# One phase for all that follows the recurrence: norms by chunks, shared expert beside routing, experts fed by slot

## What was changed

The seven phases behind the recurrence become one, `tail`, written without loops, so that all engines run through one list with semaphores between them.

- Attention output: `xT` and `x` are loaded in four wide pieces, `o` tile by tile into four buffers. The result is added for four tiles at once. After every 16 tiles (a chunk) both norms are made for the chunk while the next chunk's tiles are worked on. The second norm's variance comes from the first's. Gain and bias of `h` are applied by ScalarE when it copies the turned `h`.
- The normed rows without gain and bias go to a new buffer `nd`.
- Then come 23 jobs: nine shared-expert groups of four tiles, the seven routed experts, and the other seven shared groups. Routing runs on VectorE between the first nine jobs' products.
- Which token and gate a slot has is found by a product on TensorE: `a_hot` marks the row (0 to 127) of a token's slot, `b_hot` the slot's row of 128 times the token's number and times its gate, summed over 128 pairs of a tile and a choice.
- By these numbers GpSimd gathers each of the 21 rows of slots from `nd` straight into the chip, and scatters the gated results to `zd`, which has a row for each token and choice and was zeroed in the first phase.
- In the last seven jobs the routed part is read back in eight pieces, added, normed and stored.

```diff
@@ scratch
-        "xe": dram("xe", (ROWS, D)),
-        "ye": dram("ye", (ROWS, D)),
+        "nd": dram("nd", (N_TOK, D)),
+        "zd": dram("zd", (2 * N_TOK, D)),
@@ token_scalars, sync: one of 16 groups
                 sp.dma_start(s["xT"][:, bass.ds(i * T, T)], x_t[parity][:, :]).then_inc(xt_stored, 16)
+                sp.dma_start(s["zd"].rearrange("(b p r) d -> b p (r d)", b=B, p=P)[i], zeros[:, :]).then_inc(z_cleared, 16)
@@ build
-            phase(nc, a, s, after_attention, w)
-            phase(nc, a, s, norms, w)
-        w["hT"] = sb("hT", [P, N_TOK])
-        phase(nc, a, s, routing, w)
-        phase(nc, a, s, dispatch_and_shared, w)
-        phase(nc, a, s, experts, w)
-        phase(nc, a, s, gather, w)
-        phase(nc, a, s, last_norm, w, out)
+        phase(nc, a, s, tail, nq, out)
@@ tail: sizes and order of the jobs
+        Q, E8, KO, KF, RT = 4, 8, H * DK // P, FF // P, CAPP // P
+        CHUNKS = 4
+        CT, GROUPS, SLOTS = TILES // CHUNKS, TILES // Q, E_R * RT
+        PIECES, PT, HT = 8, TILES // 4, TILES // 8
+        O_BUFS = 4
+        JOBS = [("shared", g) for g in range(9)] + [("routed", e) for e in range(E_R)] + [("shared", g) for g in range(9, GROUPS)]
@@ tail: GpSimd
+            for c in range(CHUNKS):
+                po.wait_ge(n_ready, c + 1)
+                part = slice(CT * c, CT * (c + 1))
+                po.dma_start(s["nd"].rearrange("(t p) d -> p t d", p=P)[:, part, :], n_s[c % 2][:, :, :]).then_inc(n_stored[c % 2], 16)
+            po.wait_ge(slots_ready, 3)
+            for p in range(2):
+                po.wait_ge(n_stored[p], 16 * (CHUNKS // 2))
+            for i in range(SLOTS):
+                po.indirect_dma_start(x_e[:, i, :], None, s["nd"][:, :],
+                                      bass.IndirectOffsetOnAxis(ap=source[:, i:i + 1], axis=0),
+                                      bounds_check=N_TOK - 1, oob_is_err=False).then_inc(x_got[i // RT], 16)
+            for e in range(E_R):
+                po.wait_ge(y_copied, e + 1)
+                for t in range(RT):
+                    i = e * RT + t
+                    po.indirect_dma_start(s["zd"][:, :], bass.IndirectOffsetOnAxis(ap=target[:, i:i + 1], axis=0),
+                                          y_e[e % 2][:, t, :], None, bounds_check=2 * N_TOK - 1, oob_is_err=False).then_inc(scattered[e % 2], 16)
@@ tail: TensorE
+            def up(j, k):
...
+                m = j * KF + k
+                if m > 1:
+                    pe.wait_ge(product, m - 1)
...
+                pe.matmul(p_up[k % 2][:, 0:n], wa[:, P * k:P * k + P], x, start=True, stop=True).then_inc(up_done, 1)
+                pe.matmul(p_gate[k % 2][:, 0:n], wb[:, P * k:P * k + P], x, start=True, stop=True).then_inc(gate_up, 1)
+            def gather_slots(i):
+                pe.wait_ge(hot_ready, i + 1)
...
+                for t in range(PT):
+                    last = pe.matmul(p_slot[0:2 * 32, 0:P], b_hot[i % 2][:, t, :], a_hot[i % 2][:, t, :],
+                                     start=i == 0 and t == 0, stop=i == PIECES - 1 and t == PT - 1)
+                last.then_inc(hot_used, 1)
+            for t in range(TILES + 2):
+                if t < TILES:
+                    gate(t)
+                if 1 <= t <= TILES:
+                    turn(t - 1)
+                if t > 1:
+                    project(t - 2)
...
+                for c in range(CHUNKS - 1):
+                    since = t - CT * (c + 1) - 10
+                    if since in (0, 2, 4, 6):
+                        turn_h(Q * c + since // 2)
+                    if since in (1, 3, 5, 7):
+                        score(Q * c + since // 2)
...
+            for j in range(FIRST_ROUTED, len(JOBS)):
+                up(j, 0)
+                if j > FIRST_ROUTED:
+                    down(j - 1)
+                up(j, 1)
+                if FIRST_ROUTED <= j < LAST_ROUTED:
+                    turn_x(j - FIRST_ROUTED + 1)
+                up(j, 2)
+                up(j, 3)
+            down(len(JOBS) - 1)
@@ tail: ScalarE
+            def roots(dst, src, value, done):
+                act.wait_ge(*value)
+                own.did(act.activation(dst, src, ACT.Ln))
+                act.wait_ge(act_own, own.value())
+                act.activation(dst, dst, ACT.Exp, scale=-0.5).then_inc(done, 1)
...
+            for t in range(TILES + 1):
...
+                if t < TILES:
+                    sigmoid(t)
+                if t:
+                    copy(t - 1)
+                for c in range(CHUNKS - 1):
+                    since = t - CT * (c + 1)
+                    if since == 4:
+                        chunk_roots(c)
+                    if since in (10, 12, 14, 16):
+                        copy_h(Q * c + (since - 10) // 2)
@@ tail: VectorE
+            def make_hot(i):
+                c, tiles = i // 4, slice(PT * (i % 4), PT * (i % 4) + PT)
+                if i > 1:
+                    ve.wait_ge(hot_used, i - 1)
+                wide = lambda x, n: x[:, tiles].unsqueeze(2).broadcast_to([P, PT, n])
+                along = lambda n: iota[:, 0:n].unsqueeze(1).broadcast_to([P, PT, n])
+                first, second = b_hot[i % 2][:, :, 0:SLOTS], b_hot[i % 2][:, :, 32:32 + SLOTS]
+                own.did(ve.tensor_tensor(a_hot[i % 2][:, :, :], wide(row[c], P), along(P), ALU.is_equal))
+                step(ve.tensor_tensor(first, wide(col[c], SLOTS), along(SLOTS), ALU.is_equal))
+                step(ve.tensor_tensor(second, first, wide(gate_of[c], SLOTS), ALU.mult))
+                ve.tensor_tensor(first, first, token[:, c, tiles].unsqueeze(2).broadcast_to([P, PT, SLOTS]), ALU.mult).then_inc(hot_ready, 1)
...
+            for t in range(TILES):
+                apply_gate(t)
+                if t >= 6 and t % Q == 2:
+                    add(t // Q - 1)
+                if t > CT and t % CT == 2:
+                    ask_first(t // CT - 1)
+                if t > CT and t % CT == 3:
+                    ask_second(t // CT - 1)
+                if t > CT and t % CT == 4:
+                    scale_rows(slice(CT * (t // CT - 1), CT * (t // CT)))
+                if t > CT and t % CT == 5:
+                    give_rows(t // CT - 1)
+            add(GROUPS - 1)
+            ask_first(CHUNKS - 1)
+            ask_second(CHUNKS - 1)
+            scale_rows(slice(CT * (CHUNKS - 1), TILES))
+            give_rows(CHUNKS - 1)
...
+            for j in range(LAST_ROUTED + 1, len(JOBS)):
+                piece = j - LAST_ROUTED - 1
+                multiply(j, 0)
+                if piece:
+                    finish(piece - 1)
+                multiply(j, 1)
+                if piece:
+                    add_routed(piece)
+                multiply(j, 2)
+                if piece:
+                    ask_last(piece)
+                multiply(j, 3)
+                take(j)
...
+            for k in range(len(JOBS) - LAST_ROUTED - 1, PIECES):
+                finish(k - 1)
+                add_routed(k)
+                ask_last(k)
+            finish(PIECES - 1)
```

More of the change, by code:

```diff
@@ L1458, in sem @@
         def sem(name):
-            return signal(nc, s, "aa_" + name)
+            return signal(nc, s, "tl_" + name)
         def two(name):
             return [sem(name + "0"), sem(name + "1")]
[L1464 to L1469, removed]
@@ new lines, in tail @@
+        ones, token = sb("ones", [P, P]), sb("token", [P, 2, TILES])
+        wg, wo, wr = sb("wg", [P, H * DK]), sb("wo", [P, KO, D]), sb("wr", [P, E_R])
+        gain, bias = sb("gain", [P, 1]), sb("bias", [P, 1])
+        w1s, w3s, w2s = sb("w1s", [P, FF]), sb("w3s", [P, FF]), sb("w2s", [P, KF, D])
+        w1, w3 = ([sb(f"{n}{p}", [P, FF]) for p in range(2)] for n in ("w1", "w3"))
+        w2 = [sb(f"w2{p}", [P, KF, D]) for p in range(2)]
+        shared_space = sb("shared_space", [P, 5120])
@@ new lines, in tail @@
+        running = [sb(f"running{c}", [P, E8, TILES]) for c in range(2)]
+        best, expert, gate_of = ([sb(f"{n}{c}", [P, TILES]) for c in range(2)] for n in ("best", "expert", "gate_of"))
+        odds, den, keep, high = (sb(n, [P, TILES]) for n in ("odds", "den", "keep", "high"))
+        row, col = ([sb(f"{n}{c}", [P, TILES]) for c in range(2)] for n in ("row", "col"))
+        a_hot = [sb(f"a_hot{p}", [P, PT, P]) for p in range(2)]
+        b_hot = [sb(f"b_hot{p}", [P, PT, 2 * 32]) for p in range(2)]
@@ L1523, in _ @@
[L1523 to L1562, removed]
@@ new lines, in _, with load_expert @@
+            for t in range(O_BUFS, TILES):
+                load_o(t)
+                if t % CT == 8 and t // CT + 1 < CHUNKS:
+                    load_wide(t // CT + 1)
+                    load_x(t // CT + 1)
+            def load_expert(e):
+                p = e % 2
+                sp.dma_start(w1[p][:, :], a["W1"][e]).then_inc(ex_loaded[p], 16)
+                sp.dma_start(w3[p][:, :], a["W3"][e]).then_inc(ex_loaded[p], 16)
```

(229 more changed lines are left out.)

786 lines of the change are left out of this document (294 added, 492 removed).

## The program it belongs to

```python
# attention: o (b, t, 8 heads x 64) from the recurrence, then
o = o * sigmoid(x @ Wg)
x1 = layernorm(x + o @ Wo)                       # no gain or bias
# experts
h = layernorm(x1) * ln_g + ln_b
logits = h @ Wr                                  # 7 experts
top_vals, top_idx = top_k(logits, 2)
gates = softmax(top_vals)
pos = place of (choice, token) in its expert's list, first choices first
keep = pos < CAPACITY                            # 366
xe[expert, pos] = h[token]                       # where keep
ye = (silu(xe @ W1) * (xe @ W3)) @ W2            # per expert, 128 -> 512 -> 128
routed[token] = sum over its 2 choices of ye[expert, pos] * gate * keep
shared = (silu(h @ W1s) * (h @ W3s)) @ W2s
out = layernorm(x1 + routed + shared)            # no gain or bias
```

## Baseline

| | |
|---|---|
| time, median of 3 | 7591.2 us |
| profiled execution's own time | 7585.73 us |
| its span | 7583.9 us |
| TensorE matmul busy | 5343.7 us (70%) |
| VectorE busy | 6004.5 us (79%) |
| ScalarE busy | 2239.9 us (30%) |
| GpSimd busy | 2913.1 us (38%) |

### Profiler output for the unedited kernel

The page is one execution under the profiler, slowest core; times in us unless marked ns, Lnnn a source line. Parts: engine busy times, 40 slices in busy tenths (PEclk is TensorE's granted clock), DMA queues, the critical chain, the costliest instruction groups (busy, mean ns, idle before and its releaser), DMA issues. The chain is left out here.

```text
span 7583.9 us, 394517 instructions
## 1 busy us (share of the span) xinstructions
PE 5343.7 (70%) x157557; PEld 3912.7 (52%) x157557; DVE 6004.5 (79%) x8206; ACT 2239.9 (30%) x4511; POOL 2913.1 (38%) x1841
## 2 busy tenths in 40 slices
PE   6756666666666666666656888888888888863760
PEld 3344444444444444444435777777777777742440
DVE  6658999999999999999996777777777777745323
ACT  4453333433334334333431111111111111121220
POOL 4312222222222222222214555555555555503436
PEclk9877777777777777777778999999999999996885
DMA  2286666666666666666656777777777777731010
GB/s 71 89 295 176 192 186 187 192 192 186 186 192 192 181 191 192 187 180 189 186 148 183 226 229 228 228 228 228 227 229 229 227 229 228 228 114 49 11 49 25
DMA packets 1526204, 1362.29 MB, mean 180 GB/s; under 512 B 483556, under 2 KB 1260416, under 8 KB 1521968
## 3 DMA queue, kind: packets, MB, share of 16 engines
q1 hardware_dynamic: 1338672, 1196.61, 53.9%
q10 hardware_dynamic: 179200, 161.51, 6.7%
q0 software_dynamic: 8192, 2.75, 0.2%
HBM read 736.32 MB, written 638.19 MB: 181 GB/s over the span
## 5 line engine op out<-in xcount | busy, mean ns | idle before, releaser
L971 POOL TENSOR_TENSOR wc_k_sum<-wc_part_k 128x1024 f32<-128x1024 f32 x256 | 598.0, 2357 | 2664.4 <-DVE wc_part_k L992 2664.4
L1389 POOL TENSOR_TENSOR ac_state<-ac_state,ac_decay 128x1024 f32<-128x1024 f32 x512 | 989.5, 1933 | 805.0 <-PE ac_p_h L1255 805.0
L1255 PE MATMUL ac_p_h<-ac_state,ac_kq_in 64*64 64x64 f32 x32768 | 729.3, 227 | 391.9 <-DVE ac_rest L1416 303.3
L1351 ACT ACTIVATE ac_u<-ac_p_u 128x256 f32<-128x256 f32 x1024 | 393.6, 384 | 1779.3 <-PE ac_p_u L1272 1619.5
L1411 DVE TENSOR_TENSOR ac_p_h<-ac_p_h,ac_g_in 128x512 f32<-128x512 f32 x1024 | 716.7, 700 | 244.1 <-PE ac_p_h L1255 192.1
L1255 PEld LDWEIGHTS ac_p_h<-ac_state,ac_kq_in 64*64 64x64 f32 x32768 | 616.4, 137 | 504.3 <-issue 503.8
L1050 DVE TENSOR_TENSOR wc_ea<-wc_ea,wc_s_tmp 128x120 f32<-128x120 f32 (+14 forms) x960 | 816.9, 851 | 33.1
L1046 DVE TENSOR_TENSOR wc_s_tmp<-wc_ea 128x120 f32<-128x120 f32 (+14 forms) x960 | 815.4, 849 | 29.8
L1416 DVE TENSOR_TENSOR ac_rest<-ac_p_h,ac_v_in 128x512 f32<-128x512 f32 x1024 | 708.2, 692 | 155.1 <-PE ac_p_o L1300 128.7
L696 PE MATMUL wc_p_x<-wc_x_q,wc_now_q 128*128 128x256 f32 x1024 | 485.5, 629 | 480.5 <-DVE wc_part_k L992 480.1
L1428 DVE TENSOR_TENSOR ac_state<-ac_state,ac_p_m 128x512 f32<-128x512 f32 x960 | 654.9, 682 | 186.8 <-PE ac_p_m L1287 186.8
(11 more groups left out here) (242 smaller groups left out, 8371.8 us busy)
## 6 DMA issues: line engine op xcount, KB each, us to landing
qd<-wc_kq_t SPq DMA_DIRECT2D x256, 1024.0 KB, 5.9
ac_kq_in<-qd SPq DMA_DIRECT2D x1024, 256.0 KB, 3.9
kd<-wc_k_nat ACTq DMA_DIRECT2D x128, 1024.0 KB, 7.6
ac_k_in<-kd SPq DMA_DIRECT2D x256, 512.0 KB, 4.2
od<-wc_p_form SPq DMA_DIRECT2D x128, 512.0 KB, 3.7
td<-wc_t_form SPq DMA_DIRECT2D x128, 512.0 KB, 7.1
ac_t_in<-td SPq DMA_DIRECT2D x1024, 64.0 KB, 3.3
ac_p_in<-od SPq DMA_DIRECT2D x256, 256.0 KB
```

The source lines that it names most:

```text
L1255: last = pe.matmul(p_h[2 * C * l:2 * C * l + 2 * C, hi, at:at + DK], kq_in[q][rows, h, lo, :, :].rearrange("p x t -> p (x t)"), state[rows ...
L1389: po.tensor_tensor(part, part, decay[p][:, heads, :].rearrange("p h l -> p l h").unsqueeze(3) .broadcast_to([P, LO, 2 * HQ, DK]), ALU.mult ...
```

## Timing with the edit

Change in run time: -4.7%.

The changed kernel takes 7226.8 us (median of four runs, 7223.4 to 7231.9) against 7591.1 us for the kernel before (also a median of four): 364.3 us less, a ratio of 0.9526 with a 95% interval of 0.9514 to 0.9538. The profiled execution took 7231.89 us, its span is 7230.1 us.

A forecast was written before the change was run, and what follows sets the result against it. TensorE was taken to bound the tail: 448 us of work plus waits of some 25, 18, 40 and 20 us give about 550 to 565 us instead of 914 us, zeroing up to 5 us. Forecast 7245 us, range 7195 to 7310 us.

The forecast's parts named there:

- one-hot product: In routing on TensorE: 128 added matmuls, put at 31 us because 256 like ones took 61 us.
- The sum over TensorE: In the tail, the last 914 us: TensorE's work, with norms, routing and fetching beside it, makes 448 us.
- waits of about 103 us: In the tail, on top of TensorE's work: some 25, 18, 40 and 20 us of waits.
- the zeroing: In the first stage: clearing 8 MB of zd costs up to 5 us.
- turning, scores and counts at full clock: In the tail on TensorE: 56 us at clock 0.53 become about 30 us at full clock.
- Start and first three chunks: At the tail's start: some 25 us of waits for loads and three chunks' norms on a busy VectorE.
- Last chunk: At the last chunk's norms: some 18 us, which TensorE awaits almost idle.
- Between jobs and experts: Between jobs: some 40 us of waits, for VectorE building one-hots and small products eight times and the first gather.
- End: At the kernel's end: some 20 us for the last piece's norm and store.
- the 64-tile gather of 170 us: In the old tail: the gather of 170 us vanishes, as does the final norm as a block.
- The strongest way to no gain: Unrolled tail starves on instructions or waits on Silu, roots, scatters: about 15 us per 23 jobs, 7590 us; called unlikely.

## Review

### Why the prediction was right, and where its parts were off

**Main cause.** The time behind the recurrence fell from 928 to 567 us while TensorE's busy time in it stayed (453 and 456 us): the change removed 364 us in which TensorE stood idle (475 us before, 111 us after). By experiments that split into three: with the changed parts put one after the other again, loads tile by tile among them, the kernel took 7344.4 us, so working beside each other is worth 118 us; with the experts' results also read back by token, in 128 indirect transfers as before (this kernel leaves out the clearing of rows for choices over capacity), it took 7448.7 us, so following slots and not tokens is worth 104 us; and 142 us up to 7591.1 us came back with none of these edits. Neither hiding nor smaller work alone explains the result: hiding is a third of it by this split. The split depends on what else is undone: with the read-back by token put back alone, beside the last seven jobs, the loss is 79 us and not 104. The scatter of `h` by token was put back in no run, so what following slots is worth on that side stays open.

**Where the last 142 us lie** is read from two traces, not tried: norms with the turning and scoring of `h` take 84 us in the new form and 163 us in the old (where one pass of statistics stands for two, and the copy on ScalarE applies gain and bias; some 6 us of the difference are turning that the new form leaves to its jobs), the tiles 31 us, jobs and experts 34 us, read-back and last norm 39 us less, while routing by one-hot product takes 41 us more. What of the 31 us of the tiles belongs to loops, to adding four tiles at once or to what is left of the loads stays open, as does the share of the barriers. With the loads alone back to one tile at a time the kernel took 7241.5 us, 15 us more.

**The sum over TensorE held.** The prediction took TensorE's work as 448 us and put waits of about 103 us on top. The trace shows 456 and 111 us. Like for like they lie closer still: the prediction counted from 6670 us, where the old tail's first product starts, 14.2 us behind the recurrence. From that point on the changed kernel takes 552.8 us, 454.0 us busy and 98.8 us idle, against 448 + 103 = 551 us. The old time less 914 us, plus 550 us, is 7227 us; the forecast of 7245 us lay near the upper end of its own sum (550 to 565 us, and up to 5 us for the zeroing). Its single terms: one-hot product 31 us foreseen, 29.7 us measured; turning, scores and counts at full clock 30 us foreseen, 29 us measured (9.7 for turning, 15.4 for scores, 4.1 for counts). The rule behind it is that a stage beside a full TensorE costs what TensorE must do for it, and waits on top; the total came out within 18 us of 7245 us because the work was counted right and the waits were right in sum.

**The waits were right in sum, not in place.** That the sum fits is in part luck: terms too small and terms too large cancel. Start and first three chunks: 25 us foreseen, 44 us measured (220.9 - 176.5), or 32 us from the point where the prediction starts to count. The norms are not free beside the tiles: with norms, turning and scoring put behind the tiles the kernel took 7253.1 us; there they take 85 us, and beside the tiles they lengthen these by 47 us, 28 us of it busy time of TensorE and 19 us waits, mostly for VectorE. Last chunk: 18 us foreseen, 9 us measured, since the stretch is 13.5 us long and TensorE fills 4 us of it with the first job's products. Between jobs and experts 40 us foreseen, 41 us measured, but most of it not where it was put: 12 us in jobs 0 to 8, where VectorE's building of the one-hot operands was expected to hold things up (an `a_hot` takes 2.3 us, 2.2 us were foreseen, and no idle time of TensorE stands before the one-hot product), 3 us in the experts, 26 us in the last seven jobs. There 6 us are one wait in which VectorE does the whole first piece ahead of the next job's first product (a piece is one eighth of the routed sum, last norm and store). A later job takes 14.3 us, and 10.5 us where nothing stands beside it (136 us for thirteen, in the kernel of 7448.7 us). VectorE does a piece's steps between the job's four products, so that TensorE waits for each product in turn although neither engine is full:

```profile
7143.10 1.02 PE L1696 MATMUL tl_p_t<-tl_h_t,tl_w3s 128*128 128x512 f32 x2
7144.80 1.10 PE L1695 MATMUL tl_p_g<-tl_h_t,tl_w1s 128*128 128x512 f32 x2 [0.68 <-DVE tl_g_t L2019]
7145.73 1.02 PE L1696 MATMUL tl_p_t<-tl_h_t,tl_w3s 128*128 128x512 f32 x2
7147.91 1.10 PE L1695 MATMUL tl_p_g<-tl_h_t,tl_w1s 128*128 128x512 f32 x2 [1.16 <-DVE tl_g_t L2019]
7148.85 1.02 PE L1696 MATMUL tl_p_t<-tl_h_t,tl_w3s 128*128 128x512 f32 x2
7151.12 3.84 PE L1708 MATMUL tl_p_a<-tl_w2s,tl_g_t 128*128 128x128 f32 x32 [1.25 <-DVE tl_g_t L2019]
```

These lines are TensorE's timeline of the changed kernel (start, duration, line, tiles, and in brackets the wait and its releaser): three waits for VectorE's product in one job. With the pieces put behind the last job the kernel took 7256.1 us, so of the 82 us from the last job to the end there (16.4 us here), having them beside the jobs gains 29 us. End: 20 us foreseen, 16.4 us measured.

**Why the gather could vanish.** The prediction said that the 64-tile gather of 170 us vanishes. It does (the old stretch is 176 us long), but not because it is hidden: with the read-back by token put back beside the last seven jobs the kernel took 7306.2 us, 79 us more, since 128 transfers last 172 us and the seven jobs 99 us. It vanishes because at most 7 x 366 = 2562 of the 16384 choices have a slot, and a transfer costs GpSimd 1.0 us whether its rows have slots or not. The page before shows how few rows moved: its software queue moved 2.75 MB, where 256 transfers of 128 rows of 512 bytes could hold 16.8 MB.

```profile
q0 software_dynamic: 8192, 2.75, 0.2%
```

The Trainium skill (DMA: Bandwidth & Descriptors, Specifications) gives about 1 us to the first byte for transfers that GpSimd issues. No run here shows a first byte; GpSimd was busy 1.0 us for each transfer, and in the kernel that reads by token the data had landed after 2.3 us in the median.

**The zeroing** was put at up to 5 us. The second phase's first product starts at 478.9 us before and at 479.6 us after: under 1 us.

**The strongest way to no gain**, 15 us in each job for the instruction stream or for Silu beside the roots, did not come: in the kernel of 7448.7 us, thirteen jobs of the unrolled list keep TensorE busy for 135.5 of 136 us. The roots do change ScalarE's tables: the changed kernel has 16 + 16 table loads of 1283 ns for roots and 8 to return to Silu. The Trainium skill (ScalarE activation tables: per-element evaluation and per-set limits, What a function is on this engine) says that two functions of different sets are one such load of 1283 ns apart, and the trace agrees to the nanosecond. By ScalarE's timeline the loads of the last seven jobs fall between two Silus, and in the job shown above the Silu behind them still waits 1.9 us for TensorE:

```profile
7141.58 0.60 ACT L1868 ACTIVATE tl_act_a<-tl_p_g 128x512 f32<-128x512 f32 x1 [1.87 <-PE tl_p_g L1695]
```

### What to carry to other kernels

Sum the engine that will be full, with what the moved stages add to it, and add the waits by place; here that sum held although it did not say how much is hidden and how much is gone. Do not expect a stage to be free because it runs beside another: 85 us of norms, turning and scoring lengthened the tiles beside them by 47 us (28 us of TensorE's own work, 19 us of waits), and 65 us of routing were 41 us of TensorE's own work. Before hiding a row-by-row transfer, count how many of its rows carry anything: following the slots left 42 transfers where there had been 256.

### What the runs showed of the hardware

The unchanged recurrence does not end at the same time in each execution: in nine profiled executions its last instruction on VectorE started between 6651.8 and 6662.6 us, with the same first phases in eight of them. That is as much as the smaller effects here, so stretches were measured from the end of the recurrence. An indirect transfer took GpSimd the same 1.0 us (974 to 1005 ns in the mean of a group) as gather or scatter, with nearly all its rows in use or few of them. After 9.3 us of waiting for the last chunk's norms, TensorE's granted clock in the changed kernel was 0.50 from 6897.5 to 6901 us, the lower of its two levels (1.2 GHz), and 1.00 from 6902 to 6930 us (2.4 GHz): the first pair of 512-column instructions took 2.05 us there, the same pair later 1.02 us.
